# Turning the weights of pairs 3 to 8 in four row tiles over four shared banks, ahead of the scores

## The edit

From p = 2 on a pair is turned in four row tiles of 32 queries, each into a bank of its own; the two pairs of a group take the two halves of the same four banks. In groups 2 and 3 both pairs are turned ahead of the group's scores, and ScalarE copies either only when both have been turned. A group's product with V stands in the scores' bank s_ps 3 instead of t_ps 0. VectorE's and ScalarE's orders are moved with it. Pairs p = 0 and 1 are turned as before, in group 1's old order.

```diff
@@ -159,10 +159,9 @@
         scores_ps = ctx.enter_context(nc.psum_tensor("s_ps", [P, 4, S], F32))
         s_ps = [scores_ps[:, k, :] for k in range(4)]
-        turns_ps = ctx.enter_context(nc.psum_tensor("t_ps", [P, 2, S], F32))
-        others_ps = ctx.enter_context(nc.psum_tensor("o_ps", [P, 2, S], F32))
-        t_ps = [turns_ps[:, k, :] for k in range(2)]
-        o_ps, u_ps = [others_ps[:, k, :] for k in range(2)]
+        turned_ps = ctx.enter_context(nc.psum_tensor("t_ps", [P, 4, S], F32))
+        t_ps = [turned_ps[:, k, :] for k in range(2)]
+        o_ps, u_ps = [turned_ps[:, 2 + k, :] for k in range(2)]
         unit_bank = {unit: (t_ps[0], t_ps[1], o_ps, u_ps)[k] for units in BEHIND_TURNS.values() for k, unit in enumerate(units)}
         unit_bank.update({("Q", 0): u_ps, ("K", 0): t_ps[1], ("K", 1): o_ps, ("K", 2): t_ps[0], ("K", 3): u_ps,
...
@@ -246,21 +245,36 @@
             return V[:, i % QT, (i // QT) * HALF:(i // QT + 1) * HALF]
-        def turned_banks(p):
-
-            return others_ps if (p % 2 == 1) == (p < PAIRS - 2) else turns_ps
+        def row_tiles(p):
+
+            return 2 if p < 2 else 4
+
+        def turned_count(p):
+
+            return sum(row_tiles(k) for k in range(p + 1))
+
+        def turned_part(p, first, count):
+
+            banks, width = (2 * p, S) if p < 2 else (0, S // 2)
+            at = 0 if p < 2 else p % 2 * width
+            return turned_ps[:, banks + first:banks + first + count, at:at + width]
+
+        def turned_by_head(p, first, count):
+
+            return turned_part(p, first, count).rearrange("p z (b q) -> p z b q", q=P // row_tiles(p))
+
+        def weights_of(p, first, count):
+
+            q = P // row_tiles(p)
+            return PT[:, 2 * (p % 2):2 * (p % 2) + 2, :, first * q:(first + count) * q].rearrange("p h c (z q) -> p z (h c) q", z=count)
         def out_part(p):
-            return s_ps[p % 2][:, 0:P] if p >= PAIRS - 2 else t_ps[0][:, p % 2 * P:(p % 2 + 1) * P]
+            return s_ps[p % 2][:, 0:P] if p >= PAIRS - 2 else s_ps[3][:, p % 2 * P:(p % 2 + 1) * P]
         def spread_bank(g):
             return s_ps[0 if g < 3 else 3]
-
-        def turned_rows(p, z):
-
-            return PT[:, 2 * (p % 2):2 * (p % 2) + 2, :, z * DH:(z + 1) * DH].rearrange("p h c q -> p (h c) q")
         def was_read(unit):
...
@@ -399,21 +413,20 @@
                 head, bank = 2 * p + h, 2 * (p % 2) + h
                 act.wait_ge(maxed, head + 1)
                 if p >= 4:
-                    act.wait_ge(p_turned, 2 * (p - 4) + 2)
+                    act.wait_ge(p_turned, turned_count(p - 4))
                 nc.scalar.activation(prob[:, head % 8, :], s_ps[bank], ACT.Exp, bias=negmax[:, head:head + 1],
                                      accum_out=psumr[:, head:head + 1]).then_inc(exped, 1)
             def read_turned(p):
-                act.wait_ge(p_turned, 2 * p + 2)
+                act.wait_ge(p_turned, turned_count(p if p < 2 else p // 2 * 2 + 1))
                 if p >= 2:
                     act.wait_ge(pv_done, p - 1)
-                nc.scalar.copy(PT[:, 2 * (p % 2):2 * (p % 2) + 2, :, :].rearrange("p h c (z q) -> p z (h c) q", z=2),
-                               turned_banks(p)[:, :, :].rearrange("p z (b q) -> p z b q", q=DH)).then_inc(p_read, 1)
+                nc.scalar.copy(weights_of(p, 0, row_tiles(p)), turned_by_head(p, 0, row_tiles(p))).then_inc(p_read, 1)
             def read_lower(p):
-                act.wait_ge(p_turned, 2 * p + 1)
+                act.wait_ge(p_turned, turned_count(PAIRS - 1))
                 act.wait_ge(pv_done, p - 1)
-                nc.scalar.copy(turned_rows(p, 0), turned_banks(p)[:, 0, :].rearrange("p (b q) -> p b q", q=DH)).then_inc(p_read, 1)
+                nc.scalar.copy(weights_of(p, 0, 2), turned_by_head(p, 0, 2)).then_inc(p_read, 1)
             act.wait_ge(mod_ps, 1)
             act.wait_ge(one_added, 1)
...
@@ -441,18 +454,21 @@
             for g in range(1, GROUPS):
                 lead, other = 2 * g, 2 * g + 1
                 read_turned(lead - 2)
-                exp(lead, 0)
-                read_turned(other - 2)
                 if g == 1:
+                    exp(lead, 0)
+                    read_turned(other - 2)
                     high_unit(("Q", 1))
-                exp(lead, 1)
-                if g == 1:
+                    exp(lead, 1)
                     high_unit(("K", 5))
-                elif g == 2:
+                else:
+                    read_turned(other - 2)
+                    exp(lead, 0)
+                    exp(lead, 1)
+                exp(other, 0)
+                exp(other, 1)
+                if g == 2:
                     high_unit(("K", 6))
                     high_unit(("K", 7))
-                exp(other, 0)
-                exp(other, 1)
             read_lower(PAIRS - 2)
             read_lower(PAIRS - 1)
...
@@ -589,14 +605,14 @@
             def read_o(p, count=1):
                 dve.wait_ge(pv_done, p + count)
                 dve.wait_ge(spread_read, p // 2 + 1)
-                first = out_part(p) if count == 1 else t_ps[0][:, 0:2 * P].rearrange("p (k q) -> p k q", k=2)
+                first = out_part(p) if count == 1 else s_ps[3][:, 0:2 * P].rearrange("p (k q) -> p k q", k=2)
                 nc.vector.tensor_tensor(OT[:, p, :] if count == 1 else OT[:, p:p + 2, :], first,
                                         rows[:, p % 2, :] if count == 1 else rows[:, :, :], ALU.mult).then_inc(o_read, count)
             def read_upper(p):
-                dve.wait_ge(p_turned, 2 * p + 2)
+                dve.wait_ge(p_turned, turned_count(PAIRS - 1))
                 dve.wait_ge(pv_done, p - 1)
-                nc.vector.tensor_copy(turned_rows(p, 1), turned_banks(p)[:, 1, :].rearrange("p (b q) -> p b q", q=DH)).then_inc(p_read_dve, 1)
+                nc.vector.tensor_copy(weights_of(p, 2, 2), turned_by_head(p, 2, 2)).then_inc(p_read_dve, 1)
...
@@ -634,17 +650,23 @@
             for g in range(1, GROUPS):
                 lead, other = 2 * g, 2 * g + 1
                 units = BEHIND_TURNS[g]
+                if g > 1:
+                    invert_sums(g - 1)
                 row_max(lead, 0)
-                invert_sums(g - 1)
+                if g == 1:
+                    invert_sums(0)
                 row_max(lead, 1)
                 row_max(other, 0)
                 row_max(other, 1)
                 read_unit(units[0])
                 read_unit(units[1])
-                read_sums(g - 1)
+                if g > 1:
+                    read_sums(g - 1)
                 if g < 3:
                     read_unit(units[2])
                     read_unit(units[3])
+                if g == 1:
+                    read_sums(0)
                 read_o(lead - 2, 2)
             invert_sums(3)
             read_upper(PAIRS - 2)
...
@@ -801,7 +823,7 @@
                 for g, units in BEHIND_TURNS.items():
                     if unit in units:
-                        pe.wait_ge(p_read, 2 * g - 1 + units.index(unit) // 2)
+                        pe.wait_ge(p_read, 2 * g - 1 + units.index(unit) // 2 if g == 1 else 2 * g)
                 if unit in BEFORE_IN_BANK:
                     pe.wait_ge(*was_read(BEFORE_IN_BANK[unit]))
                 if kind == "Q":
...
@@ -834,8 +856,12 @@
                 pe.wait_ge(*was_read(("Q", p // 4)))
                 if p >= 2:
                     pe.wait_ge(exped, 2 * (p - 2) + 2)
-                if p >= 4 and p % 2 == 0:
-                    pe.wait_ge(spread_read, p // 2 - 1)
+                if p >= 4:
+
+                    if p % 2 == 0:
+                        pe.wait_ge(spread_read, p // 2 - 1)
+                    else:
+                        pe.wait_ge(o_read, 2 * (p // 2 - 1))
                 for k, (q, key) in enumerate(((Qhi, Khi), (Qlo, Khi), (Qhi, Klo))):
                     if k == 2:
                         pe.wait_ge(*was_read(("K", p)))
...
@@ -851,24 +877,18 @@
                     for unit in ((("V", 2), ("V", 3)), (("K", 4), ("V", 1)))[p]:
                         pe.wait_ge(*was_read(unit))
-                elif p == PAIRS - 2:
+                elif p % 2 == 0:
+
                     pe.wait_ge(p_read, p)
-                elif p % 2:
-
-                    if p < PAIRS - 2:
-                        for unit in BEHIND_TURNS[g - 1][2:]:
-                            pe.wait_ge(*was_read(unit))
-                if turned_banks(p) is turns_ps and p > 0:
-
-                    pe.wait_ge(o_read, 2 * (g - 1))
-                    pe.wait_ge(*was_read(BEHIND_TURNS[g - 1][1]))
+                    for unit in BEHIND_TURNS[g - 1]:
+                        pe.wait_ge(*was_read(unit))
                 pe.wait_ge(exped, 2 * p + 2)
+                q = P // row_tiles(p)
                 for h in range(2):
                     for c in range(QT):
-                        for z in range(2):
-                            r = slice(z * DH, (z + 1) * DH)
```

(19 more changed lines are left out.)

## The computation

```python
h1 = adaln(x, t, norm1_w, norm1_b)
q = (h1 @ wq).reshape(b, sq, H, DH).transpose(0, 2, 1, 3)
k, v = ...
scores = jnp.einsum('bhqd,bhkd->bhqk', q, k) / math.sqrt(DH)
attn = jax.nn.softmax(scores, axis=-1)
out = jnp.einsum('bhqk,bhkd->bhqd', attn, v)
x = out.transpose(0, 2, 1, 3).reshape(b, sq, INNER) @ wo + bo + x
```

## Where the time went without the edit

| What | Value |
|---|---|
| Median of 3 timed runs | 69.12 us (lowest 69.03) |
| Profiled execution, its own time | 68.03 us |
| Its span on the slowest core | 66.2 us (cores 65.6 to 66.2) |
| TensorE busy | 60.7 us, 92% of the span |
| VectorE, ScalarE busy | 46.0 us (69%), 41.6 us (63%) |
| Chain that ended last | 75% TensorE, 5% VectorE, 1% ScalarE |
| TensorE busy from 17.9 to 42.35 us (the stage of the turns) | 24.45 of 24.45 us, granted clock 1.00 throughout |
| Turning pair p = 4 (16 transposes) in the chain of waits | 0.50 us |

### Its profile

How to read it: one execution, slowest core, us unless ns; L and a number is a source line. 1 busy time by engine, 2 the same in 40 slices (tenths; PEclk the granted TensorE clock), 3 DMA queues, 4 the chain that set the end, 5 groups by cost and what they waited for, 6 DMA issues and landing times.

```text
span 66.2 us, 1516 instructions; the slowest of 8 cores (65.6 to 66.2 us)
## 1 busy us (share of the span) xinstructions
PE 60.7 (92%) x558; PEld 47.2 (71%) x559; DVE 46.0 (69%) x117; ACT 41.6 (63%) x90; POOL 18.2 (27%) x39
## 2 busy tenths in 40 slices
PE   5999969999999999999999999999899998999800
PEld 2337738667597698887888889889798696978700
DVE  0196682999999597996679939536487547667670
ACT  5302664729959891997839949602899889594010
POOL 4153069999998000810010002000003000003000
PEclk9999999999999999999999999999999999999999
DMA  0869999899999997000000000000000000000001
GB/s 0 220 119 298 187 323 378 302 325 237 133 228 316 339 319 285 30 0 0 5 0 0 10 0 0 0 0 0 10 0 0 0 0 0 0 0 0 0 0 40
DMA packets 2310, 6.79 MB, mean 103 GB/s; under 512 B 256, under 2 KB 768, under 8 KB 2048
## 3 DMA queue, kind: packets, MB, share of 16 engines
q1 hardware_dynamic: 2304, 6.71, 35.7%
HBM read 6.65 MB, written 0.07 MB: 101 GB/s over the span
## 4 chain that ended last, share of the span: by engine, by line
PE 75%; DMA 9%; DVE 5%; SPq 2%; issue 2%; POOL 2%; ACT 1%; DVEq 0%; ACTq 0%; POOLq 0%
PE s_ps L844 10%; PE t_ps L897 9%; DMA wk<-in_all 9%; PE o_ps L782 6%; PE t_ps L817 4%; PE t_ps L871 3%; PE o_ps L871 3%; PE s_ps L908 3%; PE s_ps L897 3%; PE s_ps L995 3%; PE t_ps L820 2%; PE t_ps L818 2%; PE t_ps L782 2%; PE s_ps L1003 2%; PE t_ps L789 2%
## 5 line engine op out<-in xcount | busy, mean ns | idle before, releaser
L403 ACT ACTIVATE prob<-s_ps,negmax 128x512 f32<-128x512 f32 x16 | 11.0, 696 | 1.7 <-DVE negmax L577 1.7
L577 DVE TENSOR_REDUCE negmax<-s_ps 128x1 f32<-128x512 f32 x16 | 10.1, 677 | 0.8 <-PE s_ps L844 0.8
L755 PE MATMUL s_ps<-const-bfloat16-1.0 128*128 128x512 bf16 x16 | 6.5, 548 | 0.8 <-PEq L1113 0.8
L356 POOL COPY rsum<-inverse 128x256 f32<-128x256 f32 x4 | 1.6, 400 | 16.3 <-DVE inverse L583 16.3
L897 PE MATMUL t_ps<-PT,V 128*64 128x128 f32 x96 | 5.9, 276 | 0.0
L897 PEld LDWEIGHTS t_ps<-PT,V 128*64 128x64 f32 x96 | 5.2, 137 | 0.9 <-issue 0.9
L410 ACT COPY PT<-t_ps 128x1024 f32<-128x1024 f32 x3 | 3.0, 1015 | 3.4 <-PE t_ps L871 3.4
L557 DVE TENSOR_TENSOR Klo<-o_ps,Khi 128x512 fp32r<-128x512 f32 x6 | 4.1, 688 | 0.8 <-ACT Khi L394 0.7
L755 PEld LDWEIGHTS s_ps<-const-bfloat16-1.0 128*128 128x128 bf16 x17 | 2.2, 135 | 3.2 <-issue 3.2
L563 DVE COPY V<-t_ps 128x512 f32<-128x512 f32 x6 | 4.0, 688 | 0.2
L394 ACT CAST Khi<-o_ps 128x512 fp32r<-128x512 f32 x6 | 3.6, 596 | 0.6 <-PE o_ps L782 0.5
(11 more groups left out here) (214 smaller groups left out, 157.5 us busy)
## 6 DMA issues: line engine op xcount, KB each, us to landing
context<-in_all SPq DMA_DIRECT2D x1, 1040.0 KB, 10.0
outs<-in_all SPq DMA_DIRECT2D x1, 1024.0 KB, 17.0
cross<-in_all SPq DMA_DIRECT2D x1, 768.0 KB, 12.1
ffn<-in_all SPq DMA_DIRECT2D x1, 768.0 KB, 19.6
wq<-in_all SPq DMA_DIRECT2D x2, 256.0 KB, 5.2
wk<-in_all SPq DMA_DIRECT2D x2, 256.0 KB, 6.1
wv<-in_all SPq DMA_DIRECT2D x2, 256.0 KB, 6.4
fw<-in_all SPq DMA_DIRECT2D x1, 512.0 KB, 18.4
```

The lines of the kernel that those rows point to most:

```text
L403: nc.scalar.activation(prob[:, head % 8, :], s_ps[bank], ACT.Exp, bias=negmax[:, head:head + 1], accum_out=psumr[:, head:head + 1]).then_i ...
L577: nc.vector.tensor_reduce(negmax[:, head:head + 1], s_ps[2 * (p % 2) + h], AX_X, ALU.max, negate=True).then_inc(maxed, 1)
L755: mm(bank[:, :], ones[:, 0:P], ones, start=True, stop=True)
```

## On the chip

Run time went up by 8.3%.

The changed kernel takes 74.40 us (median of 6 runs, 73.31 to 74.64), the kernel before 69.08 us (6 runs). Slower by 5.3 us: the ratio of the medians is 1.077, and 1.083 with a 95% interval of 1.073 to 1.093 when only the executions are compared in which neither die lagged behind the other.

A forecast was written before the change was run, and what follows sets the result against it. TensorE was taken to bound the kernel, never idle from 17.9 to 42.35 us. Group 1's wait 2.0, group 3 +0.9, group 2 about 0 and the last turns -0.5 gave +2.4 us: 71.6 us, between 70.5 and 73.2.

The forecast's parts named there:

- the wait of TensorE in group 1: Group 1: the product, now in the scores' last bank, waits for the last head's exponential; largest loss, 2.0 us.
- TensorE stands still for 2.0 us: Ahead of group 1's product: no earlier order gets shorter, so the wait costs 2.0 us of TensorE time.
- the turn of a pair in four row tiles: Turns from p = 2 on: half the moving columns, double the instructions; T estimated at 0.3 us, between 0.25 and 0.5.
- 2T + 7.2: Group 2: two turns, 2.1 us until both copies end, 3.2 of projections, 1.9 of product; 7.75 us before.
- 2T + 6.65: Group 3: two turns, 4.6 us of copies and exponentials, 1.9 of product, 0.15 of handovers; 6.35 us before.
- the V projections' wait for both of ScalarE's copies: Group 2: the V projections start only after both copies, 2.1 us after the turns.
- the product's wait for the last exponential: Group 3: the 1.9 us product can only follow ScalarE's copies and four exponentials, which take 4.6 us.
- The forecast for both groups together: Groups 2 and 3: group 3 was to lose 0.9 us and group 2 to change by about 0.
- the saving of the last two turns: Turns of the last two pairs: four row tiles were to save 0.5 us.
- the forecast +2.4: Whole kernel: the summed loss in us with T at 0.3; with T = 0.5 it was +3.7.
- The way in which it would have ended not slower: Group 1's stall under 1 us, turns saving 1.5, time 69.0 us; within 2%: 11%, faster by over 2%: 3%.

## Review

### Why the prediction was wrong

Slower was forecast with 86%, at 71.6 us with a range of 70.5 to 73.2; 74.4 us were measured. The direction was right, and so were the places where TensorE would wait and what for. What a wait costs was not, and neither was the size of one term.

**The main cause of the outcome** is the wait of TensorE in group 1. The product of the group was moved into the bank that the scores of the group's last head fill, so it must wait until ScalarE has read them: TensorE, which never stood still in this stage, stops for 2.07 us (the prediction had 2.0), and behind that its granted clock falls from 1.00 (2.4 GHz) to 0.50 (1.2 GHz), on six of the eight cores in the first profiled execution and on four of eight on another chip; on the slowest core it stayed there for 6.8 us. With the kernel before given this wait alone, and nothing else of the change, the time rose from 69.59 to 72.66 us. With the changed kernel's wait filled by matmuls that nobody reads, the product beginning no sooner, the clock stayed at 0.81 to 1.00 on every core and the time fell from 75.41 to 73.19 us on the same chip. So of the 5.7 us by which the changed kernel was slower on that chip (5.3 on the first) 2.2 are the clock. The other 3.5 are the wait's own 2.07 us and two groups of pairs that got longer.

**The step that failed outright** is that a wait costs its own length, "TensorE stands still for 2.0 us". It left out what the clock does behind a stop. On the slowest core of the changed kernel the product with V took 2.46 us for 1.97, the turning of the next two pairs 1.85 for 1.22, the scores and the first V projection kept on at 0.50; about 2.4 us in all. On the one core of the first execution whose clock was 1.000 on the mean the span was 69.8 us, 3.6 over the kernel before; on the slowest it was 72.5.

The Trainium skill, "TensorE: Matmul & The Clock Gate", section "HAM oscillation — how this bites in real kernels", tells of a kernel whose TensorE waits some 3 to 5 us for transfers and starts each next tile at the lower clock; by that, a hole in a dense stretch is paid twice. The trace agrees in kind, with 0.50 behind a hole on six of eight cores and 1.00 on all eight where there was no hole. The hole here, 2.07 us, is shorter than those that the Trainium skill tells of there, and was enough.

**The term that was mis-sized** is the turn of a pair in four row tiles, estimated at 0.3 us (0.25 to 0.5). Two pairs took 1.22 us, so 0.61 for one. With the rest of the change kept and two row tiles of 64 queries put back, two pairs took 1.18 us: half the columns in twice the transposes (64 for 32) costs the same. The prediction's two sums, with T for the turn of a pair, hold once 0.61 stands in them: group 2 (from the turns of pairs 3 and 4 to the end of their product), 2T + 7.2 = 8.4 us, measured 8.39; group 3, 2T + 6.65 = 7.9 us, measured 7.94. So the V projections' wait for both of ScalarE's copies, and the product's wait for the last exponential, were read rightly. The forecast for both groups together was +0.9 us and the saving of the last two turns 0.5 (by its own T it is 1.29 - 0.6 = 0.69); they came to +2.2 (0.64 + 1.59) and 0.18. That is 1.65 us.

With 2.4 us for the clock the two make 4 us, more than the 2.8 by which the median was missed. The two profiled executions (74.28 and 68.03 us) do bear them out: on their slowest cores the forecast +2.4, the 1.65, the 2.4 of the clock, 0.07 each for the wait and the product, less 0.28 by which the core came to the wait sooner, make 6.3 us, the difference of the spans of 72.5 and 66.2. The medians lie only 5.3 us apart. How much of that is the clock in the executions without a profile was not measured on the first chip.

The Trainium skill, "TensorEngine Tiling (Array Packing)", section "Performance Considerations", advises not to take a tiling factor from a dimension that is already small, as each matmul has an overhead of its own. The trace agrees that nothing is gained: 16 transposes with 64 moving columns and 32 with 32 both take about 0.6 us. But one transpose did get shorter, 19 ns (1.22 us for 64) against 37 (1.18 us for 32).

**The way in which it would have ended not slower** needed exponentials that came much sooner and turns at a quarter of their time. Neither came: the last exponential of group 1 ended 1.97 us behind the group's projections (24.77 against 22.80 us), and 1.98 us behind them before the change (25.06 against 23.08), and a pair's turn took 0.61 us.

### What to carry to other kernels

A wait put on a TensorE that was busy without a gap can be paid twice, its length and then what follows at half clock; look for the granted clock behind each hole on every core, since the slowest sets the time. Idle matmuls that fill the hole tell at once how much of it is the clock (2.2 us here). They don't give back the wait itself. With the product in the bank that it had before, TensorE took 2.85 us from the group's last projection to the next turn, at a clock of 0.81, where the changed kernel took 4.04 at 1.00; so look first for a bank whose last reader is done early. Narrower row tiles for transposes are to be timed by the pair before they are counted on: four tiles of 32 took 1.22 us where two of 64 took 1.18.

### What the runs showed of the hardware

A clock between the two levels: on two chips cores were granted 0.81 from some point between 13 and 18 us on, on one chip all eight in each profile, on the other six of eight in the kernel before. It ended between 21 and 33 us. Core 0 and core 2 of the kernel with its wait filled, in one execution, by stage:

```profile
18.00:23.00 5.00, 5.00 (x49) 3.63 (x46) 3.85 (x9) 4.16 (x8) 2.37 (x5) 0.81 0.96 271
...
18.00:23.00 5.00, 4.93 (x63) 3.69 (x60) 4.32 (x9) 4.19 (x8) 2.83 (x6) 1.00 0.99 293
```

Both do the same work; core 2 does more of it in the same 5 us. On the first chip no core had 0.81 in this stage, in either kernel.

The Trainium skill, "TensorE: Matmul & The Clock Gate", section "Part 1: The HAM clock gate (the "warmup" mystery)", states a limiter that takes a whole die to 13/16 of the clock, which is 0.81. The number agrees. The whole die doesn't: in that execution cores 0 and 1 had 0.81 while cores 2 and 3 of the same die had 1.00.

What is left open: why two of the eight cores of the first execution kept 1.00 behind the same 2.07 us. And what the changed kernel would take with the product back in its old bank was not settled: it took 73.12 us against 73.27 with the wait filled on the same chip, but one core's slow start set that time; the other seven had spans of 69.3 to 69.9 us, where the filled kernel's eight had 70.2 to 71.6.
